# Box attention and its neighbours: straight programs instead of loops, and a new order of three steps

## The chip, the cores and the metric

The kernel runs on one core of one Trainium2 chip. The metric is the device time of one execution in microseconds. Engines are TensorE (PE in the profile, its weight loads PEld), VectorE (DVE), ScalarE (ACT), GpSimd (POOL) and SyncE (SP), which issues the DMAs. Each runs its own program in order and waits for the others on semaphores.

## The reference, cut to what matters

The model is four layers of attention and feed-forward on x of shape (128, 64, 128). The change lies in all attentions but acts most on that of the third layer, whose scores carry a gate computed from boxes:

```python
emb = box_relational_embedding(boxes)          # log of differences and ratios of boxes, sin and cos
g = relu(einsum('bnmd,hd->bhnm', emb, Wg) + bg)
q, k, v = heads(queries @ Wq.T + bq), heads(keys @ Wk.T + bk), heads(values @ Wv.T + bv)   # 16 heads of 64
a = einsum('bhqd,bhkd->bhqk', q, k) / sqrt(64)
mn = softmax(log(clip(g, 1e-06)) + a)
out = einsum('bhqk,bhkd->bqhd', mn, v).reshape(b, nq, H * 64)
return out @ Wo.T + bo                         # added to x, whose layernorm was the queries
```

## The kernel before, in words

x stays in SBUF as 64 tiles of 128 tokens (two sequences each). The stages follow each other: l0x (attention), l0f, l1x (attention, which also projects the keys and values of the third layer and stores them), l1f, l2x (box attention), l2f, l3x and l3a (attentions), l3e (experts). A barrier ends each stage.

The five attentions are software pipelines over the 64 tiles. Every engine has a function `step(far, ahead, a, b, ...)` that issues its instructions for several tiles at once, `far` two tiles ahead of `a`, `d` three behind it. `run_steps` (L280) repeats it: the first eight tiles and the last eight are written out as straight code, and tiles 8 to 55 are a loop of six rounds of eight steps on each engine, in which tile numbers, addresses and semaphore values are registers. In l0x, l3x and l3a the DMA queue has a loop of its own, which the change doesn't touch.

In l2x (L1540 to L2053) the order of the calls in `step` is the order on the engine.

- TensorE: `score` (L1975, 64 matmuls), `gate` (L1958, L1963), `project_queries` (L1933, in two halves), `turn_probs` (L1949), `put_out` (L2029), `attend` (L1991), `turn_inputs` (L2003, after it waited for `tile_done` of the output), `turn_boxes` (L2012, L2014, after it waited for `boxes_spread`).
- VectorE: `maxima` (L1773), `shift` (L1781), `statistics` (L1745), `keep_queries(a, 0)` (L1767, the eviction of the first half), `normalize(ahead)` (L1761), `keep_queries(a, 1)`, `floor(ahead)` (L1788, L1790), `whole_turns(a)` (L1796, L1799), `gate(b)` (L1809), `add_output(d)` (L1827), `moments` and `add_eps`, `sums` (L1816), `invert` (L1822, the reciprocal).
- POOL: `relate(ahead)` (three products, L1677, L1682, L1686), `fraction(a)` (L1695), `spread_boxes(far)` (the query boxes copied by L1668, the key boxes multiplied by L1670), `rstd_of(far)` (L1662), `divide(b)` (L1701).
- ACT: `exponentials` (L1884), `keep_turned` (L1889, two evictions), `sines` (L1879), `keep_attended` (L1895), `keep_inputs` (L1864), `keep_spread` (L1869), `logs` (L1874). Three functions need their table loaded each step.
- SP loads the keys and values of a tile four tiles ahead, 512 KB each.

`floor` waits for the third product of `relate`, `fraction` for `whole_turns`, `divide` for `invert`, `relate` runs behind `divide` on POOL.

Of the kernel before, what the change touches and what calls it, by code (L numbers as in the profile page):

```python
# [18 lines left out]
P = 128  # L19
# [13 lines left out]
def bcast(ap, dims):  # L33

    return bass.AP(ap.tensor, ap.offset, [list(ap.ap[0])] + [list(d) for d in dims])
# [27 lines left out]
class Phase:  # L63
# [11 lines left out]
    def sem(self, label):  # L75
        self.sems.append(self.nc.alloc_semaphore(f"{self.name}_{label}"))
        return self.sems[-1]
# [200 lines left out]


def run_steps(engine, tiles, parts, step, slots=RINGS):  # L280
    def step_at(n):
        step(*[Step(0, n + k, 0, slots) if 0 <= n + k < tiles else None for k in parts])

    for n in range(-max(parts), slots):
        step_at(n)
    with engine.Fori(0, (tiles - slots) // slots - 1) as i:
        base, rounds = engine.snap(i * slots), engine.snap(i * 16)
        for m in range(slots):
            step(*[Step(base, slots + m + k, rounds, slots) for k in parts])
    for n in range(tiles - slots, tiles - min(parts)):  # L290
        step_at(n)


def wait_tile(engine, semaphore, tile, lag=0):
# [1245 lines left out]
def box_attention_phase(nc, g, boxes, keys_in, values_in, wqT_in, bq, bv_in, woT_in, bo, wg, bg, constants):  # L1540
# [67 lines left out]
    keys_loaded, values_loaded = ([sem(f"{name}_loaded_{n}") for n in range(RINGS)] for name in ("keys", "values"))  # L1608
    stats_ready, mean_ready, var_eps_ready, rstd_ready, normed_ready = (
        sem(n) for n in ("stats_ready", "mean_ready", "var_eps_ready", "rstd_ready", "normed_ready"))  # L1610
    boxes_spread, boxes_turned, spread_ready = sem("boxes_spread"), sem("boxes_turned"), sem("spread_ready")
    inputs_turned, inputs_ready = sem("inputs_turned"), sem("inputs_ready")
    difference_ready, scaled_once, relation_ready, raised, floored_ready, logs_ready, turns_ready, rounded_ready, fraction_ready, embedding_ready = (
        sem(n) for n in ("difference_ready", "scaled_once", "relation_ready", "raised", "floored_ready", "logs_ready", "turns_ready", "rounded_ready",
# [11 lines left out]
    with nc.Block() as block:  # L1626
# [27 lines left out]
        @block.gpsimd  # L1654
        def _(pool):
            pool.wait_ge(weights_loaded, n_loads)
            pool.wait_ge(prepared, 1)

            def rstd_of(tile):
                s = tile.of(2)  # L1660
                wait_tile(pool, var_eps_ready, tile)
                nc.gpsimd.tensor_tensor(rstd[:, s:s + 1], var_eps[:, s:s + 1], g.minus_half[:, 0:1], ALU.pow).then_inc(rstd_ready, 1)  # L1662

            def spread_boxes(tile):
                s = tile.of(2)
                wait_tile(pool, boxes_turned, tile, 2)
                f = box_features[:, bass.ds(tile.t, 1), :, :].rearrange("p a m k -> p (a m k)")
                nc.gpsimd.tensor_copy(query_boxes[:, s, :, :].rearrange("p m (r k) -> p m r k", k=kinds),  # L1668
                                      bcast(f[:, 0:2 * kinds], [(kinds, 2), (0, P // kinds), (1, kinds)]))
                nc.gpsimd.tensor_tensor(key_boxes[:, s, :, :].rearrange("p m (r k) -> p m r k", k=kinds),  # L1670
                                        bcast(f[:, 2 * kinds:4 * kinds], [(kinds, 2), (0, P // kinds), (1, kinds)]),
                                        bcast(same_key[:, :], [(0, 2), (kinds, P // kinds), (1, kinds)]), ALU.mult).then_inc(boxes_spread, 1)

            def relate(tile):
                s = tile.of(2)
                wait_tile(pool, spread_ready, tile)
                nc.gpsimd.tensor_tensor(relation[:, s, 0, :].rearrange("p (c s n) -> p c s n", s=PAIR, n=SEQ),  # L1677
                                        bcast(spread[:, s, 0:P], [(0, blocks), (SEQ, PAIR), (1, SEQ)]),
                                        bcast(spread[:, s, 2 * P:2 * P + 8], [(1, blocks), (blocks, PAIR), (0, SEQ)]),
                                        ALU.subtract).then_inc(difference_ready, 1)  # L1680
                wait_tile(pool, difference_ready, tile)
                nc.gpsimd.tensor_tensor(relation[:, s, 1, :].rearrange("p (c n) -> p c n", n=P),  # L1682
                                        relation[:, s, 0, :].rearrange("p (c n) -> p c n", n=P),
                                        bcast(spread[:, s, P:2 * P], [(0, blocks), (1, P)]), ALU.mult).then_inc(scaled_once, 1)
                wait_tile(pool, scaled_once, tile)
                nc.gpsimd.tensor_tensor(relation[:, s, 0, :].rearrange("p (c s n) -> p c s n", s=PAIR, n=SEQ),  # L1686
                                        relation[:, s, 1, :].rearrange("p (c s n) -> p c s n", s=PAIR, n=SEQ),
                                        bcast(spread[:, s, 2 * P + 8:2 * P + 16], [(1, blocks), (blocks, PAIR), (0, SEQ)]),
                                        ALU.mult).then_inc(relation_ready, 1)

            def fraction(tile):
                s = tile.of(2)
                wait_tile(pool, rounded_ready, tile)
                wait_tile(pool, gates_ready, tile, 2)
                nc.gpsimd.tensor_tensor(embedding[:, s, :], relation[:, s, 0, :], relation[:, s, 1, :],  # L1695
                                        ALU.subtract).then_inc(fraction_ready, 1)

            def divide(tile):
                s = tile.of(2)
                wait_tile(pool, recip_ready, tile)  # L1700
                nc.gpsimd.tensor_tensor(probs[:, s, :].rearrange("p (j k) -> p j k", k=SEQ),  # L1701
                                        gated[:, s, :].rearrange("p (j k) -> p j k", k=SEQ),
                                        bcast(recip[:, s, :], [(1, HEADS), (0, SEQ)]), ALU.mult).then_inc(probs_ready, 1)

            def step(far, ahead, a, b, c, d):
                if ahead:
                    relate(ahead)
                if a:
                    fraction(a)
                if far:  # L1710
                    spread_boxes(far)
                    rstd_of(far)
                if b:
                    divide(b)

            run_steps(pool, tiles, parts, step)

        @block.vector
        def _(dve):
# [104 lines left out]
            def add_output(tile):  # L1824
                wait_tile(dve, output_ready, tile)
                row = tile_of(g, tile.t)
                nc.vector.tensor_tensor(row, row, out_bank, ALU.add).then_inc(tile_done, 1)  # L1827

            def step(far, ahead, a, b, c, d):
                if b:  # L1830
                    maxima(b)
                    shift(b)
                if far:
                    statistics(far)
                if a:
                    keep_queries(a, 0)
                if ahead:
                    normalize(ahead)
                if a:
                    keep_queries(a, 1)  # L1840
                if ahead:
                    floor(ahead)
                if a:
                    whole_turns(a)
                if b:
                    gate(b)
                if d:
                    add_output(d)
                if far:
                    moments(far)  # L1850
                    add_eps(far)
                if b:
                    sums(b)
                    invert(b)
# [2 lines left out]

        @block.scalar
        def _(act):
            def keep_inputs(tile):  # L1860
                s = tile.of(2)
                wait_tile(act, inputs_turned, tile)
                wait_tile(act, queries_projected[1], tile, 2)
                nc.scalar.copy(inputs_T[:, s, :], input_bank).then_inc(inputs_ready, 1)  # L1864

            def keep_spread(tile):
                wait_tile(act, boxes_turned, tile)
                wait_tile(act, relation_ready, tile, 2)
                nc.scalar.copy(spread[:, tile.of(2), :], spread_bank).then_inc(spread_ready, 1)  # L1869

            def logs(tile):
                s = tile.of(2)
# [25 lines left out]
            def step(far, ahead, a, b, c, d):  # L1898
                if b:
                    exponentials(b)  # L1900
                if c:
                    keep_turned(c, 0)
                    keep_turned(c, 1)
                if a:
                    sines(a)
                if c:
                    keep_attended(c, 0)
                    keep_attended(c, 1)
                if ahead:
                    keep_inputs(ahead)  # L1910
                if far:
                    keep_spread(far)
                if ahead:
                    logs(ahead)
# [4 lines left out]
        def _(pe):  # L1919
# [85 lines left out]
            def turn_boxes(tile, projected):  # L2005
# [1 line left out]
                if projected:  # L2007
                    wait_tile(pe, queries_ready[1], projected)
                wait_tile(pe, spread_ready, tile, 1)
                wait_tile(pe, boxes_spread, tile)  # L2010
                for m in range(2):
                    nc.tensor.transpose(spread_bank[:, P * m:P * m + P], query_boxes[:, s, m, :], g.ident[:, :])  # L2012
                for m in range(2):
# [1179 lines left out]
```

## Time and profile before

| | |
|---|---|
| median of three runs | 4378.15 us (4376.51 to 4379.44) |
| profiled execution | 4375.71 us, of which its span 4373.6 |
| busy in the span | PE 3053.0 us (70%), DVE 2797.5 (64%), ACT 2046.2 (47%), POOL 1892.6 (43%) |
| mean granted clock of TensorE | 0.832 |

In the rows below times are microseconds from the start of the span unless marked ns; L1773 is line 1773 of the kernel. The end of a matmul is modelled. "Issue" is time in which an engine waited for nothing that the profile shows.

### The profile page before, as it was taken

The page shows a single profiled execution, that of the slowest core. Times are in us where ns is not written, and L with a number is a line of the kernel's source. Part 1 is how long each engine was busy: PE and PEld are TensorE (multiplying, and loading weights), DVE is VectorE, ACT ScalarE, POOL GpSimd, SP SyncE. Part 2 cuts the span into 40 slices and gives each one's busy share as a digit, 9 for nine tenths or more (in the row PEclk, how much of TensorE's full clock was granted, in tenths as well). Part 3 has the DMA queues.
Part 4 walks back from the last instruction along what each step waited for, and adds up shares of the span by engine and source line. Part 5 has one row for each costly group of instructions (what it writes and reads, how often), then busy time and mean ns, then how long its engine had stood idle before and what let it go on. Part 6 is the DMA issues. An engine that isn't in the chain of part 4 may idle for free. (4 is left out here: it accounts for less than half of the span.)

```text
span 4373.6 us, 89948 instructions
## 1 busy us (share of the span) xinstructions
PE 3053.0 (70%) x31028; PEld 2385.4 (55%) x31028; DVE 2797.5 (64%) x7665; ACT 2046.2 (47%) x4483; POOL 1892.6 (43%) x1853
## 2 busy tenths in 40 slices
PE   5998179999521126999999601994999399932995
PEld 4776046666411115888888600773777277732553
DVE  4776866666567766888888520225776677765555
ACT  3674045555234444767777300442666166611331
POOL 3664111111111105766667256553665366557442
PEclk9998589999655557999999655996999599955997
DMA  3000033333499703323222111223000000011225
GB/s 73 13 11 6 0 112 129 123 128 124 95 194 154 84 0 100 94 86 95 90 89 89 45 37 50 74 70 96 13 12 5 3 1 0 1 66 47 63 66 152
DMA packets 276071, 294.09 MB, mean 67 GB/s; under 512 B 40918, under 2 KB 227162, under 8 KB 275290
## 3 DMA queue, kind: packets, MB, share of 16 engines
q1 hardware_dynamic: 250842, 251.81, 23.5%
q0 software_dynamic: 16640, 34.37, 2.3%
q10 hardware_dynamic: 8320, 4.19, 0.3%
q8 instruction: 184, 3.01, 0.3%
q14 instruction: 85, 0.70, 0.1%
HBM read 133.14 MB, written 157.16 MB: 66 GB/s over the span
## 5 line engine op out<-in xcount | busy, mean ns | idle before, releaser
L1258 POOL TENSOR_TENSOR l1x_rstd<-l1x_var_eps,minus_half 128x1 f32<-128x1 f32 x64 | 37.0, 578 | 509.8 <-DVE l1x_var_eps L1458 509.7
L1115 PE MATMUL l1f_psum<-ident_bf,l1f_hidden_ints 128*128 128x128 bf16 x256 | 30.2, 311 | 291.1 <-DVE l1f_hidden_ints L1060 291.1
L2876 POOL DMA_INDIRECT regions_out<-l3e_answers,l3e_answer_row x136 | 134.8, 991 | 156.5 <-DVE l3e_answers L3008 153.2
L1115 PEld LDWEIGHTS l1f_psum<-ident_bf,l1f_hidden_ints 128*128 128x128 bf16 x256 | 26.0, 145 | 300.4 <-DVE l1f_hidden_ints L1060 300.4
L411 POOL TENSOR_TENSOR l3a_probs<-l3a_probs,l3a_negmax 128x1024 f32<-128x1024 f32 x64 | 121.6, 1900 | 137.3 <-DVE l3a_negmax L629 137.3
L411 POOL TENSOR_TENSOR l3x_probs<-l3x_probs,l3x_negmax 128x1024 f32<-128x1024 f32 x64 | 121.6, 1900 | 135.4 <-DVE l3x_negmax L629 135.4
L411 POOL TENSOR_TENSOR l0x_probs<-l0x_probs,l0x_negmax 128x1024 f32<-128x1024 f32 x64 | 121.6, 1900 | 135.3 <-DVE l0x_negmax L629 135.3
L2477 POOL DMA_INDIRECT rows_out<-l2f_answers,l2f_answer_row x128 | 122.5, 957 | 130.8 <-DVE l2f_answers L2575 83.1
L1695 POOL TENSOR_TENSOR l2x_embedding<-l2x_relation 128x512 f32<-128x512 f32 x64 | 81.4, 1272 | 211.2 <-DVE l2x_relation L1799 211.2
L2921 PE MATMUL l3e_psum<-l3e_w_in,l3e_rows_T 128*128 x272 | 155.1, 652 | 19.7 <-issue 13.4
L2960 ACT ACTIVATE l3e_rows_T<-l3e_psum,l3e_ln_shift,l3e_ln_scale 128x128 f32<-128x128 f32 x136 | 62.2, 457 | 205.0 <-PE l3e_psum L2914 205.0
L2471 POOL DMA_INDIRECT rows_in<-l2f_send,l2f_row_to x128 | 122.8, 959 | 73.4 <-issue 73.4
L1343 PEld LDWEIGHTS l1x_psum<-values_block,l1x_probs_T 128*128 128x128 f32 x1024 | 123.6, 198 | 53.2 <-issue 53.2
L1421 ACT COPY l1x_next_values<-l1x_psum 128x512 f32<-128x512 f32 x128 | 74.9, 585 | 165.6 <-PE l1x_psum L1332 165.6
L2552 ACT ACTIVATE l2f_hidden_buf<-l2f_psum,l2f_fc_bias 128x512 f32<-128x512 f32 x128 | 87.9, 687 | 135.6 <-PE l2f_psum L2517 135.6
L2509 PE MATMUL l2f_psum<-ident,l2f_rows 128*128 128x128 f32 x128 | 19.7, 278 | 186.0 <-DMA l2f_rows<-rows_in 186.0
L1773 DVE TENSOR_REDUCE l2x_negmax<-l2x_psum 128x16 f32<-128x1024 f32 x64 | 78.4, 1225 | 104.0 <-PE l2x_psum L1975 103.9
L2707 POOL DMA_INDIRECT regions_in<-l3e_send,l3e_row_to x128 | 125.4, 979 | 43.2 <-issue 33.4
L2572 DVE TENSOR_TENSOR l2f_route_T<-l2f_psum,l2f_fc_bias 128x512 f32<-128x512 f32 x32 | 22.1, 692 | 190.2 <-PE l2f_psum L2526 190.2
L2996 DVE TENSOR_TENSOR l3e_hidden_buf<-l3e_act_buf,l3e_psum 128x256 f32<-128x256 f32 x136 | 57.3, 421 | 132.8 <-ACT l3e_act_buf L2970 117.2
L1332 PE MATMUL l1x_psum<-l1x_wvT,l1x_context_T 128*64 128x512 f32 x512 | 137.9, 618 | 1.0 <-DVE l1x_next_keys L1484 1.0
L483 PEld LDWEIGHTS l0x_psum<-values_block,l0x_probs_T 128*128 128x128 f32 x1024 | 122.5, 196 | 29.6 <-ACT l0x_probs_T L553 29.5
(510 smaller groups left out, 11348.5 us busy)
## 6 DMA issues: line engine op xcount, KB each, us to landing
regions_in<-zeros SPq DMA_DIRECT2D x1, 33800.0 KB, 256.8
next_keys<-l1x_next_keys SPq DMA_DIRECT2D x64, 512.0 KB, 2.6
next_values<-l1x_next_values SPq DMA_DIRECT2D x64, 512.0 KB, 2.8
l2x_keys_T<-next_keys SPq DMA_DIRECT2D x64, 512.0 KB, 3.7
l2x_values<-next_values SPq DMA_DIRECT2D x64, 512.0 KB, 3.6
l3e_rows<-regions_in SPq DMA_DIRECT2D x136, 65.0 KB
rows_in<-zeros SPq DMA_DIRECT2D x1, 8320.0 KB, 59.7
l2f_rows<-rows_in SPq DMA_DIRECT2D x32, 260.0 KB, 2.6
```

Source lines behind the costliest of these rows:

```text
L411: nc.gpsimd.tensor_tensor(probs[:, s, :].rearrange("p (h k) -> p h k", k=SEQ), probs[:, s, :].rearrange("p (h k) -> p h k", k=SEQ), bcast( ...
L483: last = nc.tensor.matmul(attend_bank[:, 36 * c:36 * c + 36], probs_T[:, tile.of(2), P * c:P * c + P], values_block[:, tile.slot, :, c, :, ...
L1332: last = nc.tensor.matmul(next_banks[q][SEQ * h:SEQ * h + SEQ, :], context_T[:, tile.of(2), SEQ * q:SEQ * q + SEQ], wvT[:, 512 * h:512 * h ...
L1343: last = nc.tensor.matmul(attend_bank[:, 36 * c:36 * c + 36], probs_T[:, tile.of(2), P * c:P * c + P], values_block[:, tile.slot, :, c, :, ...
L1695: nc.gpsimd.tensor_tensor(embedding[:, s, :], relation[:, s, 0, :], relation[:, s, 1, :], ALU.subtract).then_inc(fraction_ready, 1)
L1773: nc.vector.tensor_reduce(negmax[:, s, :].rearrange("p (b j) -> p b j", j=pairs), score_banks.rearrange("p b (j k) -> p b j k", k=SEQ), X, ...
L2471: pool.indirect_dma_start(rows_in[:, :], bass.IndirectOffsetOnAxis(row_to[:, j, t:t + 1], 0), send[:, t, j, :], None).then_inc(rows_sent, 16)
L2477: pool.indirect_dma_start(rows_out[:, :], bass.IndirectOffsetOnAxis(answer_row[:, n % BUFS, s:s + 1], 0), answers[:, n % BUFS, s, :], None ...
L2552: nc.scalar.activation(hidden_buf[:, n % 2, c, :], raw_bank[c], ACT.Relu, bias=fc1_bias[:, n // per_expert, c:c + 1]).then_inc(hidden_read ...
L2707: pool.indirect_dma_start(rows_in[:, :], bass.IndirectOffsetOnAxis(row_to[:, m % SENT, j, s:s + 1], 0), send[:, m % SENT, s, j, :], None). ...
L2876: pool.indirect_dma_start(rows_out[:, :], bass.IndirectOffsetOnAxis(answer_row[:, b, :], 0), answers[:, b, :], None).then_inc(answers_sent ...
L2921: nc.tensor.matmul(psum[:, i % 2, :], rows_T[:, i % 2, :], w12_in[:, bass.ds(experts[i], 1), :].rearrange("p a h -> p (a h)"), start=True, ...
```

## The change

`run_steps` writes out all 64 tiles as straight code. In l2x the query boxes are spread by ACT, between the evictions of the turned probabilities and the sine, with a semaphore of their own; ACT waits once for the prepared constants. VectorE does both query evictions before `normalize`, and adds the output before the gate.

```diff
 def run_steps(engine, tiles, parts, step, slots=RINGS):
-    def step_at(n):
+    for n in range(-max(parts), tiles - min(parts)):
         step(*[Step(0, n + k, 0, slots) if 0 <= n + k < tiles else None for k in parts])
-
-    for n in range(-max(parts), slots):
-        step_at(n)
-    with engine.Fori(0, (tiles - slots) // slots - 1) as i:
-        base, rounds = engine.snap(i * slots), engine.snap(i * 16)
-        for m in range(slots):
-            step(*[Step(base, slots + m + k, rounds, slots) for k in parts])
-    for n in range(tiles - slots, tiles - min(parts)):
-        step_at(n)
...
-            def spread_boxes(tile):
+            def spread_keys(tile):
                 s = tile.of(2)
                 wait_tile(pool, boxes_turned, tile, 2)
                 f = box_features[:, bass.ds(tile.t, 1), :, :].rearrange("p a m k -> p (a m k)")
-                nc.gpsimd.tensor_copy(query_boxes[:, s, :, :].rearrange("p m (r k) -> p m r k", k=kinds),
-                                      bcast(f[:, 0:2 * kinds], [(kinds, 2), (0, P // kinds), (1, kinds)]))
...
                 if a:
                     keep_queries(a, 0)
+                    keep_queries(a, 1)
                 if ahead:
                     normalize(ahead)
-                if a:
-                    keep_queries(a, 1)
-                if ahead:
                     floor(ahead)
                 if a:
                     whole_turns(a)
+                if d:
+                    add_output(d)
                 if b:
                     gate(b)
-                if d:
-                    add_output(d)
...
         def _(act):
+            act.wait_ge(prepared, 1)
...
+            def spread_queries(tile):
+                wait_tile(act, boxes_turned, tile, 2)
+                f = box_features[:, bass.ds(tile.t, 1), :, :].rearrange("p a m k -> p (a m k)")
+                nc.scalar.copy(query_boxes[:, tile.of(2), :, :].rearrange("p m (r k) -> p m r k", k=kinds),
+                               bcast(f[:, 0:2 * kinds], [(kinds, 2), (0, P // kinds), (1, kinds)])).then_inc(query_boxes_ready, 1)
...
                     keep_turned(c, 1)
+                if far:
+                    spread_queries(far)
                 if a:
                     sines(a)
...
-                wait_tile(pe, boxes_spread, tile)
+                wait_tile(pe, query_boxes_ready, tile)
+                wait_tile(pe, key_boxes_ready, tile)
```

## Rows read from the trace of the kernel before

**Rows 1.** One line's instructions (l2x maxima): durations, count, first and last start; two stretches.
```profile
L1773 DVE TENSOR_REDUCE l2x_negmax<-l2x_psum x11: 1224/1225/1225, 1719.3 to 1832.3; 128x16 f32<-128x1024 f32 x11
...
L1773 DVE TENSOR_REDUCE l2x_negmax<-l2x_psum x56: 1224/1225/1226, 1753.2 to 2401.6; 128x16 f32<-128x1024 f32 x56
```

**Rows 2.** Waits of TensorE in l2x: us in total, times, longest us.
```profile
PE l2x_psum L2012 <- POOL l2x_key_boxes L1670: 52.3, 59, 6.2
PE l2x_psum L1975 <- issue: 18.6, 5, 4.0
```

**Rows 3.** The same line's instructions around one turn of the loop.
```profile
L1773 DVE TENSOR_REDUCE l2x_negmax<-l2x_psum x3: 1224/1225/1225, 1832.3 to 1859.7; 128x16 f32<-128x1024 f32 x3
```

**Rows 4.** Stretch behind that turn: length, PE busy, granted clock, DMA share, GB/s.
```profile
1856.00:1866.00 10.00, 8.38 (x98) 0.50 0.18 54
```

**Rows 5.** Timeline of one l2x step: start, duration, engine, line; in brackets idle before, releaser.
```profile
2014.78 2.05 PE L1933 MATMUL l2x_psum<-l2x_inputs_T,l2x_wqT 128*128 128x128 f32 x16
...
2016.55 1.06 POOL L1686 TENSOR_TENSOR l2x_relation<-l2x_relation,l2x_spread 128x512 f32<-128x512 f32 x1
...
2016.58 1.17 DVE L1761 SCALAR_TENSOR_TENSOR l2x_normed<-x_resident,l2x_mean_var,l2x_rstd 128x128 f32<-128x128 f32 x1
...
2017.60 2.00 PE L2029 MATMUL l2x_psum<-l2x_woT,l2x_attended_T 128*128 128x128 f32 x16
2017.68 0.68 DVE L1767 TENSOR_TENSOR l2x_queries_T<-l2x_psum,l2x_bq 128x512 f32<-128x512 f32 x1
2018.28 0.47 DVE L1788 TENSOR_SCALAR l2x_relation<-l2x_relation,l2x_floor_phase 128x512 f32<-128x512 f32 x1
...
2019.91 0.43 DVE L1799 TENSOR_SCALAR l2x_relation<-l2x_relation 128x512 f32<-128x512 f32 x1
...
2020.42 1.27 POOL L1695 TENSOR_TENSOR l2x_embedding<-l2x_relation 128x512 f32<-128x512 f32 x1 [2.81 <-DVE l2x_relation L1799]
...
2021.63 0.40 POOL L1668 COPY l2x_query_boxes<-l2x_box_features 128x256 f32 x1
...
2021.72 0.63 ACT L1879 ACTIVATE l2x_embedding<-l2x_embedding 128x512 f32<-128x512 f32 x1 [2.04 <-POOL l2x_embedding L1695]
...
2021.78 0.33 PE L2003 MATMUL l2x_psum<-ident,l2x_normed 128*128 128x128 f32 x1 [0.17 <-DVE x_resident L1827]
...
2021.98 0.62 POOL L1670 TENSOR_TENSOR l2x_key_boxes<-l2x_box_features,l2x_same_key 128x256 f32<-128x256 f32 x1
...
2022.66 0.44 PE L2012 MATMUL l2x_psum<-ident,l2x_query_boxes 128*128 128x128 f32 x2 [0.55 <-POOL l2x_key_boxes L1670]
...
2023.18 0.25 DVE L1822 RECIPROCAL l2x_recip<-l2x_total 128x16 f32<-128x16 f32 x1
...
2023.37 1.16 PE L1975 MATMUL l2x_psum<-l2x_keys_T,l2x_queries_T 64*64 64x64 f32 x64
...
2023.51 1.90 POOL L1701 TENSOR_TENSOR l2x_probs<-l2x_gated,l2x_recip 128x1024 f32<-128x1024 f32 x1 [0.41 <-DVE l2x_recip L1822]
```

**Rows 6.** All 64 normalises of l2x: shortest, median and longest in ns.
```profile
L1761 DVE SCALAR_TENSOR_TENSOR l2x_normed<-x_resident,l2x_mean_var,l2x_rstd x64: 341/1164/1181, 1663.8 to 2404.9; 128x128 f32<-128x128 f32 x64
```

**Rows 7.** Fetches (packets, MB, share): straight l0x (358 to 400), straight l2x (2340 to 2400).
```profile
q8 instruction: 4, 0.07, 0.6%
...
q8 instruction: 8, 0.13, 0.9%
```

**Rows 8.** Maxima of l1x inside its loop and at its straight end.
```profile
L1469 DVE TENSOR_REDUCE l1x_negmax<-l1x_psum x43: 1223/1225/1227, 702.2 to 1071.7; 128x16 f32<-128x1024 f32 x43
...
L1469 DVE TENSOR_REDUCE l1x_negmax<-l1x_psum x8: 1223/1225/1226, 1063.0 to 1123.9; 128x16 f32<-128x1024 f32 x8
```

**Rows 9.** Score evictions of l0x inside its loop and at its straight end.
```profile
L617 DVE TENSOR_TENSOR l0x_probs<-l0x_psum,l0x_mask_add x47: 1224/1224/1226, 97.7 to 351.1; 128x1024 f32<-128x1024 f32 x47
...
L617 DVE TENSOR_TENSOR l0x_probs<-l0x_psum,l0x_mask_add x9: 1224/1225/1225, 356.6 to 400.5; 128x1024 f32<-128x1024 f32 x9
```

**Rows 10.** Groups by line: count, busy us, mean ns, idle before: an ACT copy of this size.
```profile
L548 ACT COPY l0x_inputs_T<-l0x_psum 128x256 f32<-128x256 f32 x64 | 23.8, 372 | 3.2 <-PE l0x_psum L439 1.7
```

More of the change, by code:

```diff
@@ L1610, in box_attention_phase @@
         sem(n) for n in ("stats_ready", "mean_ready", "var_eps_ready", "rstd_ready", "normed_ready"))
-    boxes_spread, boxes_turned, spread_ready = sem("boxes_spread"), sem("boxes_turned"), sem("spread_ready")
+    query_boxes_ready, key_boxes_ready, boxes_turned, spread_ready = (
+        sem(n) for n in ("query_boxes_ready", "key_boxes_ready", "boxes_turned", "spread_ready"))
     inputs_turned, inputs_ready = sem("inputs_turned"), sem("inputs_ready")
@@ L1667, in spread_boxes @@
                 f = box_features[:, bass.ds(tile.t, 1), :, :].rearrange("p a m k -> p (a m k)")
-                nc.gpsimd.tensor_copy(query_boxes[:, s, :, :].rearrange("p m (r k) -> p m r k", k=kinds),
-                                      bcast(f[:, 0:2 * kinds], [(kinds, 2), (0, P // kinds), (1, kinds)]))
                 nc.gpsimd.tensor_tensor(key_boxes[:, s, :, :].rearrange("p m (r k) -> p m r k", k=kinds),
                                         bcast(f[:, 2 * kinds:4 * kinds], [(kinds, 2), (0, P // kinds), (1, kinds)]),
-                                        bcast(same_key[:, :], [(0, 2), (kinds, P // kinds), (1, kinds)]), ALU.mult).then_inc(boxes_spread, 1)
+                                        bcast(same_key[:, :], [(0, 2), (kinds, P // kinds), (1, kinds)]), ALU.mult).then_inc(key_boxes_ready, 1)
             def relate(tile):
@@ L1710, in step @@
                 if far:
-                    spread_boxes(far)
+                    spread_keys(far)
                     rstd_of(far)
```

## The prediction

> **What bounds the kernel now.** I read the pace of each attention first, from the first and last start of one VectorE line in a stretch, then who kept TensorE waiting, and then one step of the box attention (l2x) instruction by instruction. The 0.2% used below is about what a measurement of this kernel can tell from no change (8.8 us).
>
> In l2x one tile costs 11.30 us while nothing interrupts (11 starts of L1773, 1719.3 to 1832.3, ten steps), but 56 starts from 1753.2 to 2401.6 take 648.4 us, which is 26 us more than 55 such steps [rows 1]. The waits of TensorE say where: five times it stood 3.7 us before L1975 for "issue", that is for nothing that the profile shows, 18.6 us in all [rows 2]. A loop of eight tiles that covers tiles 8 to 55 goes round five times, and around one of these three starts lie 27.4 us apart, 1832.3 to 1859.7, where two steps are 22.6 [rows 3]. So this is the turn of TensorE's own loop, where its next instructions are not there yet. The granted clock then stands at 0.50, its lower level of 1.2 GHz [rows 4]; before it had been at 2.4 GHz, with the engine idle only for that gap between. This makes the gap dearer: 26/5 = 5.2 us a turn.
>
> The other 11.3 us are a cycle that I followed backwards. TensorE stops at L2012 for POOL's key boxes (0.55 us) and at L2003 for VectorE's output (0.17) [rows 5]; over the stage the first makes 52.3 us in 59 stops, one of them of 6.2 [rows 2]. Without the two it would step in 11.31 - 0.72 = 10.59 us. The key boxes come behind `fraction` and the query copy on POOL, `fraction` behind `whole_turns` on VectorE, and that behind a normalise (L1761) of 1.17 us [rows 5]. The same normalise can take 0.34 us; 1.16 is the median of 64 [rows 6]. In the step it starts 0.03 us behind POOL's third `relate` product (L1686, 2016.55 to 2017.61) and ends 0.14 us behind it [rows 5]: VectorE stands there until POOL's instruction is over. So 0.8 us of VectorE are lost in each step, in the very chain that TensorE waits for.
>
> **The change part by part.**
>
> *Straight programs, l2x.* The turns of the loop go. Straight stretches exist in this trace: the first eight tiles and the last eight of each stage. In l2x they run without the issue stop, with eight 16 KB fetches of instructions in 60 us under full key and value loads; in l0x with four in 42 us [rows 7]. So I take 0 for fetching and book the whole 26 us. Bounds: a stop can come back as dear as a turn (5.2 us each); a gain beyond 26 us has no row.
>
> *Straight programs, the others.* l1x: 43 starts from 702.2 to 1071.7 inside the loop, 8.80 us a step; 8 starts, 1063.0 to 1123.9, behind it, 8.70 [rows 8]. Straight steps for 48 tiles: 48 x 0.10 = 4.6 us. l0x: 253.4/46 = 5.51 us inside, 43.9/8 = 5.49 behind [rows 9]; 48 x 0.01 to 0.02, and l3x and l3a are the same function. I take 0.8 us for the three together, between 0 and 2.9 (48 x 0.02 x 3).
>
> *Normalise behind the query evictions.* `keep_queries(a, 1)` needs the second half of TensorE's projection, whose end is 2014.78 + 2.05 = 2016.83 [rows 5]. It would wait some 0.3 us at its new place; behind it on VectorE are normalise and floor, and floor needs L1686 anyway, which ends at 2017.61. So this wait is covered, and 0.69 us of work now lies in time in which VectorE stood. Floor starts right behind the held normalise, 0.07 us after L1686 as `keep_queries` does now (2017.68), instead of 2018.28: 0.60 us earlier [rows 5]. Normalise's reader L2003 comes 3.9 us later, so nobody waits for it. If the cover were gone (L1686 over earlier), the wait would cost up to those 0.3 us a step.
>
> The Trainium skill (SBUF — State Buffer, section SBUF: two separate sides) calls the port that VectorE's two-input instructions share with POOL an exclusive lock: who starts first holds it for the whole instruction. The trace agrees for POOL first (the 1.17 us). With normalise first, POOL would stand instead, and the sum would be that of the second rival.
>
> *ACT spreads the query boxes.* POOL loses the copy: key boxes start at its 2021.63 instead of 2021.98, 0.35 us earlier [rows 5]. ACT gains a copy of 128x256. No row has this one; the nearest are ACT's 0.372 us for a copy of that size out of PSUM and POOL's own 0.40 [rows 10, 5]. I take 0.37, between 0 and 1.3, since any of these lie in the 2.04 us in which ACT waits for `fraction` [rows 5]; beyond 2.04 it would delay the sine. It waits for the box turn of two tiles earlier, long done. Queued behind it are the sine and the evictions of attended; TensorE needs its result at L2012, over 2 us later. ACT's and TensorE's added waits have nothing late behind them.
>
> *Output ahead of the gate.* TensorE's 0.17 us at L2003 goes. VectorE could now wait there for `put_out`, with gate, sums and the reciprocal behind it; how near it comes is worked out next.
>
> *The new cycle.* Call W the end of `whole_turns`. POOL: fraction W + 0.08, key boxes end 0.08 + 1.21 + 0.62 = W + 1.91; L2012 at W + 1.96; scores at W + 2.67 (2023.37 - 2022.66); `put_out` ends at 2017.60 + 2.00 = 2019.60, which is 7.54 us after that step's scores start (2023.37 less one step of 11.31), so at W + 10.21. VectorE comes to the output at the next W. Its own cycle runs through POOL: floor to the end of the reciprocal 2018.28 to 2023.43, 5.15 us; 0.08 to the divide; divide and three `relate` products 5.41 (the divide of one step earlier, 2023.51 - 11.31 = 2012.20, to 2017.61); 0.07 to floor. Sum 10.71 us [rows 5]. So the step is 10.71, TensorE with its 10.59 waits 0.12 at L2012, and `put_out` is ready 0.5 us before VectorE asks. What ends last is then divide and `relate` on POOL with VectorE's floor to reciprocal.
>
> *Sum.* From 1719.3 to 2401.6 are 58 steps, 682.3 us [rows 1]; 58 x 10.71 = 621.2. That is 61.1 us less, of which 26 from the turns and 35 from the shorter step. With 4.6 for l1x and 0.8: 66.5 us. The profiled execution took 4375.71 us, of which its span is 4373.6 and 2.1 lie round it; it would come to 4309.2. The median of the three runs shown, 4378.15, lies 2.4 us above it; against that, 4311.6.
>
> **The rivals.**
> 1. *TensorE sets the step.* If the POOL cycle is 0.1 us shorter than I add up (its handovers are read at one step), TensorE's 10.59 counts: 58 x 0.12 = 7 us more, 4304.6. Speaking for it: the two differ by 1%.
> 2. *Normalise gets ahead of POOL.* If VectorE reaches it before L1686 starts, that product waits for normalise's 0.34 us, on the chain that now decides: 10.71 + 0.34 = 11.05, 58 x 0.34 = 20 us less gain, 4331. Against it: by the terms above normalise arrives at W + 8.0 (scores at 2.67, projection done 4.77 later, one eviction of 0.6) and L1686 starts at W + 7.5 (reciprocal done at 3.09, 0.08, then 4.35 of divide and two products), so 0.5 us would have to be wrong. The lock as the Trainium skill tells it (SBUF — State Buffer, above) has this side too; no row here shows it.
> 3. *The shorter step doesn't come.* If the order finds another lock at 11.3 us, as the present one is held by 0.03 us, the straight programs alone are left: 4378.15 - 31.4 = 4346.7. For it: the present lock holds in most of the 64 tiles [rows 6]; against it: its cause is removed by order, not by chance.
> 4. *The stops move instead of going.* If straight code in l2x has five stops of its own, 26 us return: 4337.6.
> 5. *Slower: straight programs outrun their fetch.* Five engines then stream what four stages now loop over. Each stop costs up to 5.2 us; from 13 of them (66.5/5.2) the gain is gone, and from 15 it is slower by over 0.2%. One at every eight tiles in the five stages would be 40, 208 us less 66.5: about 4520. For it: the fetches are new to the loops of four stages. Against it: the straight stretches show none [rows 7, 9]. The Trainium skill (Runtime: NRT & Kernel Launch, section Instruction fetch mechanics) gives TensorE a buffer of 2048 instructions refilled in blocks of 16 KiB: by that the smaller loops needed no fetch and now will, but a crossing of blocks is called mostly hidden, which leaves this chance small.
> That the loops remain is no case: the diff removes the only branch of `run_steps`.
>
> **How the numbers follow.** Forecast (10.6 to 10.85 us a step, turns gone) 0.63, its own range 4304 to 4320; rival 1 0.10, rival 2 0.08, rival 3 0.06, rival 4 0.06, rival 5 0.05; 0.02 for mixes near no change. I predict 4311.6. A range of 4298 to 4338 takes in rivals 1, 2 and 4, with 0.1 us a step below rival 1, and leaves out rivals 3 and 5 and the mixes: 0.13. Faster by over 0.2% 0.93, within 0.02, slower 0.05.
>
> **What would show it.** Starts of L1773 evenly 10.7 us apart, with no issue wait of 3.7 us before the score matmuls and the clock at 2.4 GHz throughout l2x; normalise some 0.7 us long, ending just behind L1686, with floor right behind it; TensorE's wait for key boxes near 0.1 us and none for the output; the query copy inside ACT's wait for `fraction`; l1x steps of 8.70. Wrong would be issue waits in any straight attention, VectorE waiting at the output for `put_out`, or steps of 11 us and more.

## The result, and the profile after

The changed kernel takes 4310.92 us (median of four runs, 4307.79 to 4315.45) against 4377.74 for the kernel before: a ratio of 0.9848 with a 95% interval of 0.9831 to 0.9865. The profiled execution took 4311.95 us, its span 4310.2.

Starts of the l2x maxima, then of the l1x maxima inside the pipeline (duration shortest, median, longest; first and last start), in the kernel after:

```profile
L1763 DVE TENSOR_REDUCE l2x_negmax<-l2x_psum x64: 1223/1224/1226, 1679.1 to 2354.9; 128x16 f32<-128x1024 f32 x64
...
L1763 DVE TENSOR_REDUCE l2x_negmax<-l2x_psum x56: 1223/1224/1226, 1703.7 to 2293.0; 128x16 f32<-128x1024 f32 x56
...
L1460 DVE TENSOR_REDUCE l1x_negmax<-l1x_psum x42: 1224/1225/1226, 700.2 to 1057.3; 128x16 f32<-128x1024 f32 x42
```

l2x steps are even now: 55 of them take 589.3 us, 10.71 each, where the kernel before had 56 starts over 648.4 [rows 1]. In l1x 41 steps take 357.1 us, 8.71 each, where the loop had 8.80 [rows 8].

TensorE's and VectorE's waits in the middle of l2x, 1700 to 2300 us of the kernel after (us in total, times, longest):

```profile
PE l2x_psum L2011 <- POOL l2x_key_boxes L1660: 12.7, 55, 1.0
```
```profile
DVE l2x_negmax L1763 <- PE l2x_psum L1973: 49.9, 56, 1.1
DVE l2x_queries_T L1757 <- PE l2x_psum L1931: 11.3, 56, 0.2
```

TensorE waits only for the key boxes, 12.7/55 = 0.23 us a step; its waits for the output [rows 5] and for "issue" [rows 2] are gone. VectorE waits 0.20 us for the second half of the projection. The clock over most of l2x (length; busy of each engine; granted clock; DMA share; GB/s), and the fetch queue on the page (packets, MB, share):

```profile
1700.00:2350.00 650.00, 636.39 (x11768) 575.92 (x11765) 572.96 (x1088) 543.12 (x788) 458.80 (x422) 1.00 0.32 98
```
```profile
q8 instruction: 251, 4.11, 0.4%
```

The clock is at its upper level, 2.4 GHz, throughout. The straight programs fetch more, 251 packets on this queue for 184 of the kernel before, and nothing waits for them. In l2x, though, the loop had fetched as much: in 60 us inside it, between two turns (1880 to 1940 of the kernel before), come the eight packets that [rows 7] show in 60 us of straight code. The second line is the first stop at a turn, 1853.83 to 1857.62, with one packet in it:

```profile
q8 instruction: 8, 0.13, 0.8%
```
```profile
q8 instruction: 1, 0.02, 1.9%
```

Each of the five stops holds one such packet, which fits an engine that is short of its next block of instructions, and writing the loop out adds no fetches here. The packets that are new lie in the other four attentions.

One l2x step of the kernel after (start, duration, engine, line; in brackets the idle time before and its releaser):

```profile
2002.84 1.90 POOL L1691 TENSOR_TENSOR l2x_probs<-l2x_gated,l2x_recip 128x1024 f32<-128x1024 f32 x1 [0.76 <-DVE l2x_recip L1812]
...
2007.20 1.06 POOL L1676 TENSOR_TENSOR l2x_relation<-l2x_relation,l2x_spread 128x512 f32<-128x512 f32 x1
2007.23 0.69 DVE L1757 TENSOR_TENSOR l2x_queries_T<-l2x_psum,l2x_bq 128x512 f32<-128x512 f32 x1 [0.20 <-PE l2x_psum L1931]
...
2007.84 0.56 DVE L1751 SCALAR_TENSOR_TENSOR l2x_normed<-x_resident,l2x_mean_var,l2x_rstd 128x128 f32<-128x128 f32 x1
2007.97 2.00 PE L2028 MATMUL l2x_psum<-l2x_woT,l2x_attended_T 128*128 128x128 f32 x16
2008.33 0.47 DVE L1778 TENSOR_SCALAR l2x_relation<-l2x_relation,l2x_floor_phase 128x512 f32<-128x512 f32 x1
2008.63 0.42 ACT L1864 COPY l2x_query_boxes<-l2x_box_features 128x256 f32<-128x256 f32 x1
...
2010.30 0.28 DVE L1817 TENSOR_TENSOR x_resident<-x_resident,l2x_psum 128x128 f32<-128x128 f32 x1
...
2011.77 0.63 ACT L1875 ACTIVATE l2x_embedding<-l2x_embedding 128x512 f32<-128x512 f32 x1 [1.43 <-POOL l2x_embedding L1685]
...
2012.46 0.41 PE L2011 MATMUL l2x_psum<-ident,l2x_query_boxes 128*128 128x128 f32 x2 [0.22 <-POOL l2x_key_boxes L1660]
...
2013.23 0.25 DVE L1812 RECIPROCAL l2x_recip<-l2x_total 128x16 f32<-128x16 f32 x1
```

Read as a cycle (each engine hands over to the next): divide to the end of the third product 2002.84 to 2008.26, 5.42 us; 0.07 to floor; floor to the end of the reciprocal 2008.33 to 2013.48, 5.15; 0.08 to the next divide. That is 10.72, the step that is measured. Normalise is 0.56 us long and still ends 0.14 behind the product, as in [rows 5], but starts 0.64 into it; floor runs 0.07 behind the product. The query copy (0.42) lies in ACT's idle time, of which 1.43 us are left of 2.04. `put_out` ends at 2009.97, the output starts at 2010.30.

By stretches of the two profiled spans, before to after: l2x (first to last maxima) 737.5 to 675.9, 61.6 less; l1x 546.4 to 541.8, 4.6 less; l0x and l3x 0.4 and 0.3 less; l3a 347.7 to 344.1. Stretches that the change doesn't touch took 7.8 us more together (from l3x to l3a 3.2, l1f 1.4, l2f 0.9, l3e 2.3). Together that is 62.7 of the span's 63.4 us.

### The profile page after: what moved, and what is told of

Read it like the earlier page. It is cut to its first block and busy times, and to the rows that moved or that the text cites. A ratio compares the mean times of both kernels' runs of the same rounds, so it can differ in the third digit from the quotient of the medians.

```text
span 4310.2 us, 87171 instructions
## 1 busy us (share of the span) xinstructions
PE 3035.0 (70%) x31028; PEld 2377.0 (55%) x31028; DVE 2774.4 (64%) x7665; ACT 2059.7 (48%) x4547; POOL 1871.0 (43%) x1789
## 5 line engine op out<-in xcount | busy, mean ns | idle before, releaser
L1691 POOL TENSOR_TENSOR l2x_probs<-l2x_gated,l2x_recip 128x1024 f32<-128x1024 f32 x64 | 121.7, 1901 | 56.6 <-DVE l2x_recip L1812 56.6
L474 PEld LDWEIGHTS l3x_psum<-values_block,l3x_probs_T 128*128 128x128 f32 x1024 | 122.5, 196 | 29.1 <-ACT l3x_probs_T L544 29.0
```

Source lines behind the costliest of these rows:

```text
L474: last = nc.tensor.matmul(attend_bank[:, 36 * c:36 * c + 36], probs_T[:, tile.of(2), P * c:P * c + P], values_block[:, tile.slot, :, c, :, ...
```

## The experiments

The theory is the prediction's: loop turns and a cycle that is shorter because normalise leaves POOL's product and the key boxes come earlier, each with its size. The rivals are other owners of each gain, and other causes of the hold. Below, "58 steps" are the fourth to the 61st interval of the l2x maxima, 682.3 us in the kernel before and 621.6 after. Before ran at 4374.73 us beside e1 to e4, 4377.3 beside e5 to e8, 4378.66 beside e9 to e11.

**e1_straight_only**: the kernel before with the new `run_steps` alone.

```diff
 def run_steps(engine, tiles, parts, step, slots=RINGS):
-    def step_at(n):
+    for n in range(-max(parts), tiles - min(parts)):
         step(*[Step(0, n + k, 0, slots) if 0 <= n + k < tiles else None for k in parts])
...
```


> The straight programs alone, l2x in the order of before. Theory (two separate gains): no issue wait before the score matmuls of l2x, its steps stay at 11.31 us with normalise held behind POOL's third product; l1x steps 8.71; about 31 us less than before, near 4346. Rival (the loops held the old order in its lock): the step of l2x falls below 11 us without any reordering, and the time goes towards 4311. Rival (stops move into straight code): issue waits remain, under 10 us gained.

Measured: 4341.68 us, ratio 0.9920 (0.9900 to 0.9941); 58 steps 656.0 us, all of 11.31; l1x steps 8.71. Normalise is held as before. Timeline of e1:

```profile
2021.64 1.06 POOL L1677 TENSOR_TENSOR l2x_relation<-l2x_relation,l2x_spread 128x512 f32<-128x512 f32 x1
2021.75 1.10 DVE L1752 SCALAR_TENSOR_TENSOR l2x_normed<-x_resident,l2x_mean_var,l2x_rstd 128x128 f32<-128x128 f32 x1
```

So the straight programs are worth 26.3 us in l2x, the term of 26, and 4.8 in l1x (546.4 to 541.6).

**e2_order_only**: the three l2x edits with the loops of before.

```diff
 def run_steps(engine, tiles, parts, step, slots=RINGS):
-    for n in range(-max(parts), tiles - min(parts)):
+    def step_at(n):
         step(*[Step(0, n + k, 0, slots) if 0 <= n + k < tiles else None for k in parts])
...
+    with engine.Fori(0, (tiles - slots) // slots - 1) as i:
...
```


> The three edits of l2x, with the loops kept. Theory: steps between two turns 10.71 us, five turns with an issue wait of some 3.7 us and the lower clock behind each, some 5 us a turn; about 35 us less than before, near 4343. Rival (a turn of the loop hides the shorter step, or the shorter step the turn): a gain under 20 or over 50 us.

Measured: 4351.55 us, 0.9943 (0.9925 to 0.9960); steps of 10.715 between the turns, 58 steps 654.9 us. TensorE's waits in e2:

```profile
PE l2x_psum L2020 <- POOL l2x_key_boxes L1669: 29.5, 57, 5.9
...
PE l2x_psum L1982 <- issue: 22.3, 5, 4.8
```

The median falls by 23.2 us, not by the expected 35. The five stops are back, 4.5 us each where they were 3.7 [rows 2]. With 58 steps of 10.715 the turns cost 654.9 - 621.5 = 33.4 us, 6.7 a turn: dearer beside the shorter step than the 5.2 of the kernel before. Its profiled execution lost another 4 us at the start of l0x, where no edit made them (last section).

**e5_tensor_straight**: the kernel before, with TensorE's l2x program alone straight; all others keep their loops.

```diff
-            run_steps(pe, tiles, parts, step)
+            run_straight(pe, tiles, parts, step)
```


> The kernel before, with TensorE's program of l2x alone written out straight; all other engines and stages keep their loops. Theory (the turn's cost is TensorE's own missing instructions): no issue wait before the score matmuls, no step over 12 us, about 26 us less than before, near 4349. Rival (every engine's turn costs, TensorE only waits longest): steps of 13 us or more remain at the turns, under 10 us gained.

Measured: 4349.22 us, 0.9937 (0.9922 to 0.9952); 58 steps 656.1 us. TensorE's longest entries in e5 from 1640 to 2445 us, the stretch round l2x:

```profile
PE l2x_psum L2017 <- POOL l2x_key_boxes L1675: 60.1, 64, 6.2
PE l2f_psum L2281 <- DVE l2f_send L2261: 25.7, 3, 22.0
```

No issue entry at the score matmuls is left. 26.2 us (682.3 less 656.1) come from one engine's program, and e1 has 656.0: the stops are TensorE's own, and the loops of the others cost nothing in l2x. The fetch queue brought 176 packets for 184: straight, TensorE fetches less in l2x than with its loop.

**e3_straight_spread**: straight programs and ACT's query boxes, VectorE in the order of before.

```diff
                     keep_queries(a, 0)
-                    keep_queries(a, 1)
                 if ahead:
                     normalize(ahead)
+                if a:
+                    keep_queries(a, 1)
...
-                if d:
-                    add_output(d)
                 if b:
                     gate(b)
+                if d:
+                    add_output(d)
```


> Straight programs and the query boxes on ACT; VectorE keeps the order of before. Key boxes come 0.35 us earlier, so TensorE and VectorE run ahead of POOL and normalise arrives before POOL's third product. Theory A (normalise then slips in ahead and costs POOL nothing): 10.7 us a step, near 4311. Theory B (normalise takes the port first and POOL's third product waits for its 0.34 us): about 11.0 us a step, near 4330. Theory C (the lock stays): 11.31 us a step, near 4346.

Measured: 4310.98 us, 0.9847 (0.9829 to 0.9866); 58 steps 620.0 us, of 10.69. The same time as the whole change, as theory A has it. Timeline of e3:

```profile
2005.73 1.28 POOL L1672 TENSOR_TENSOR l2x_relation<-l2x_relation,l2x_spread 128x512 f32<-128x512 f32 x1
...
2006.84 0.34 DVE L1751 SCALAR_TENSOR_TENSOR l2x_normed<-x_resident,l2x_mean_var,l2x_rstd 128x128 f32<-128x128 f32 x1
2007.08 1.06 POOL L1676 TENSOR_TENSOR l2x_relation<-l2x_relation,l2x_spread 128x512 f32<-128x512 f32 x1
2007.12 0.69 DVE L1757 TENSOR_TENSOR l2x_queries_T<-l2x_psum,l2x_bq 128x512 f32<-128x512 f32 x1
2008.17 0.48 DVE L1778 TENSOR_SCALAR l2x_relation<-l2x_relation,l2x_floor_phase 128x512 f32<-128x512 f32 x1 [0.36 <-POOL l2x_relation L1676]
```

In e1 normalise began 0.11 us behind the third product's start; here it begins 0.24 ahead of it. That is a shift of 0.35 us, the time by which the query copy had put the key boxes off on POOL [rows 5]. It runs in 0.34 us, and the product starts 0.07 behind the second one, as in the kernel after: POOL loses nothing by it. Normalise does start under the second product, with 0.17 us of that left, and is not lengthened. Floor then waits for POOL anyway.

**e4_straight_norm**: straight programs and the move of normalise alone.

```diff
                     keep_queries(a, 0)
-                if ahead:
-                    normalize(ahead)
-                if a:
                     keep_queries(a, 1)
                 if ahead:
+                    normalize(ahead)
                     floor(ahead)
```


> Straight programs and normalise behind both query evictions; POOL keeps the query copy, the output stays behind the gate. Theory: floor 0.6 us earlier, and then the way through TensorE is the longer one (scores to the second eviction, normalise, floor, whole turns, fraction, copy, key boxes: 4.77 + 0.05 + 0.60 + 0.27 + 2.06 + 3.02): 10.77 us a step, near 4315. Rival (the move of normalise alone does little, the copy is what counts): above 11.1 us a step, near 4335 or more.

Measured: 4318.53 us, 0.9866 (0.9847 to 0.9884); 58 steps 628.9 us, of 10.84. Timeline of e4, and in a second fence TensorE's wait in it from 1700 to 2300:

```profile
2000.21 1.06 POOL L1677 TENSOR_TENSOR l2x_relation<-l2x_relation,l2x_spread 128x512 f32<-128x512 f32 x1
...
2001.22 0.34 DVE L1752 SCALAR_TENSOR_TENSOR l2x_normed<-x_resident,l2x_mean_var,l2x_rstd 128x128 f32<-128x128 f32 x1
```
```profile
PE l2x_psum L2001 <- POOL l2x_key_boxes L1661: 20.2, 56, 1.3
```

Normalise now starts 0.05 us before the end of the product and is not held. TensorE's wait for the key boxes, 0.36 us a step, is what keeps e4 above the change's 0.23. TensorE's wait for the output is gone too, with the output still behind the gate.

**e9_straight_out**: e1 and the output ahead of the gate, alone.

```diff
-                if b:
-                    gate(b)
                 if d:
                     add_output(d)
+                if b:
+                    gate(b)
```


> Straight programs, and of the edits of l2x the output ahead of the gate alone. Theory: TensorE's short wait for the output goes, but its next wait, for the key boxes, grows by as much: steps stay at 11.31 us, near 4342. Rival (the output held TensorE's chain): some 0.17 us a step less, near 4332.

Measured: 4343.61 us in one run; 58 steps 656.3 us, as e1's 656.0. Alone it brings nothing: key boxes still come 0.8 us late (43.0 us in 53 waits).

**e6_one_input**: e1, with the normalise written so that its only tensor input is x, mean and rstd being scalars of a partition.

```diff
-                nc.vector.scalar_tensor_tensor(normed[:, s, :], tile_of(g, tile.t), mean_var[:, s, 0:1], bcast(rstd[:, s:s + 1], [(0, P)]),
-                                               ALU.subtract, ALU.mult).then_inc(normed_ready, 1)
+                nc.vector.tensor_scalar(normed[:, s, :], tile_of(g, tile.t), mean_var[:, s, 0:1], rstd[:, s:s + 1],
+                                        ALU.subtract, ALU.mult).then_inc(normed_ready, 1)
```


> Straight programs, order of before, query copy on POOL; only the normalise of l2x is written with two scalars per partition, so that it reads one tensor from SBUF instead of two. Theory (the hold comes from its second SBUF input): normalise 0.34 us throughout, steps near 10.7 us, near 4312. Rival (any such instruction is held by a running POOL product): normalise stays near 1.1 us and the step at 11.31, near 4342.

Measured: 4339.9 us, 0.9919 (0.9904 to 0.9934); 58 steps 652.3 us. Timeline of e6:

```profile
2006.58 1.06 POOL L1677 TENSOR_TENSOR l2x_relation<-l2x_relation,l2x_spread 128x512 f32<-128x512 f32 x1
2006.68 1.04 DVE L1752 TENSOR_SCALAR l2x_normed<-x_resident,l2x_mean_var,l2x_rstd 128x128 f32<-128x128 f32 x1
```

The theory missed: the form with one input is held as well, 1.04 us, ending 0.08 behind the product. Free, it takes 0.34 us like the other form (the shortest of the 64 takes 335 ns).

**e10_straight_short**: e1, with the third product on a quarter of its columns.

```diff
-                nc.gpsimd.tensor_tensor(relation[:, s, 0, :].rearrange("p (c s n) -> p c s n", s=PAIR, n=SEQ),
+                nc.gpsimd.tensor_tensor(relation[:, s, 0, 0:P].rearrange("p (c s n) -> p c s n", s=PAIR, n=SEQ),
...
```


> Straight programs, order of before, with POOL's third product cut to a quarter of its columns, which leaves out part of the relation. Theory (normalise stands until POOL's running product is over): it ends some 0.15 us behind the short product, so it takes 0.34 to 0.5 us instead of 1.1, and the step falls to about 10.6 us. Rival (its length has nothing to do with that product): it stays near 1.1 us and the step above 11.2.

Measured: 4310.53 us in one run; 58 steps 618.1 us, of 10.66. Timeline of e10:

```profile
2005.25 0.40 POOL L1677 TENSOR_TENSOR l2x_relation<-l2x_relation,l2x_spread 128x128 f32<-128x128 f32 x1
2005.34 0.46 DVE L1752 SCALAR_TENSOR_TENSOR l2x_normed<-x_resident,l2x_mean_var,l2x_rstd 128x128 f32<-128x128 f32 x1
```

Normalise starts as early in the product as in e1 and ends 0.15 us behind it, as there: its length follows POOL's instruction. The product became 0.66 us shorter and the step 0.65.

**e7_short_third**: the kernel after with the same short product.

> The changed kernel, with POOL's third product of l2x cut to a quarter of its columns, which leaves out part of the relation. Theory (POOL's divide and products with VectorE's floor to reciprocal set the step): about 0.7 us come off that cycle, TensorE's own 10.59 us remain, so the step falls from 10.72 to about 10.6 us, some 7 us less than the changed kernel. Rival (TensorE or another way sets it already): steps stay at 10.7 us.

Measured: 4298.39 us, 0.9820 (0.9805 to 0.9835); 58 steps 609.2 us, of 10.50. TensorE has no listed wait from 1700 to 2300 and is busy for 599.85 of the 600 us. Two of its groups there, the output and the query boxes (last column: idle time before them, us, over the whole stretch):

```profile
L2028 PE MATMUL l2x_psum<-l2x_woT,l2x_attended_T 128*128 128x128 f32 x912 | 114.1, 278 | 0.0
...
L2011 PE MATMUL l2x_psum<-ident,l2x_query_boxes 128*128 128x128 f32 x114 | 23.4, 287 | 0.2
```

POOL's cycle lost 0.66 us and the step only 0.22: so TensorE sets it at 10.50, and POOL with VectorE had set it in the kernel after.

**e8_moments_early**: the kernel after, with `moments` and `add_eps` taken out of the floor-to-reciprocal chain.

```diff
                     statistics(far)
+                    moments(far)
+                    add_eps(far)
                 if a:
                     keep_queries(a, 0)
...
-                if far:
-                    moments(far)
-                    add_eps(far)
```


> The changed kernel, with VectorE's moments and the addition of eps moved from behind the gate to the place before the query evictions, where VectorE waits anyway. Theory: 0.28 us leave the cycle of floor to reciprocal, which falls to 10.43, so TensorE's 10.59 us count: steps of about 10.6, some 7 us less than the changed kernel, near 4304. Rival (the evictions come later and floor with them): steps of 10.72 us or more.

Measured: 4304.12 us (five runs), 0.9836 (0.9823 to 0.9850); 58 steps 612.5 us, of 10.56. Timeline of e8, and in a second fence TensorE's only wait in it from 1700 to 2300:

```profile
2010.28 1.07 POOL L1676 TENSOR_TENSOR l2x_relation<-l2x_relation,l2x_spread 128x512 f32<-128x512 f32 x1
...
2011.13 0.36 DVE L1751 SCALAR_TENSOR_TENSOR l2x_normed<-x_resident,l2x_mean_var,l2x_rstd 128x128 f32<-128x128 f32 x1
2011.42 0.47 DVE L1778 TENSOR_SCALAR l2x_relation<-l2x_relation,l2x_floor_phase 128x512 f32<-128x512 f32 x1
```
```profile
PE l2x_psum L2010 <- POOL l2x_key_boxes L1660: 0.2, 1, 0.2
```

TensorE's listed wait is all but gone without any work left out: it is busy for 596.74 of the 600 us, so some 0.06 us a step are still idle, which is what parts 10.56 from the 10.50 of e7. What holds TensorE there was not followed. l2x is 9.1 us shorter than in the changed kernel, the best complete version here. The ratio intervals of the two overlap, so their run times alone don't show it; the steps of the two traces do, 10.70 to 10.73 in one and 10.55 to 10.67 in the other.

**e11_spread_moments**: the same move in e3, so without the normalise and output moves.

> Straight programs, query boxes on ACT, and the moments ahead of the query evictions; normalise stays between the two evictions and the output behind the gate. Theory (the spread alone already freed VectorE, the two moves of VectorE's order add nothing): steps of about 10.55 us, near 4304, as with all of them. Rival (with the moments in front, normalise falls behind the start of POOL's third product again): 11 us or more a step.

Measured: 4326.6 us, 0.9884 (0.9868 to 0.9901); 58 steps 639.5 us, of 11.03. Timeline of e11, and in a second fence TensorE's waits in it from 1700 to 2300:

```profile
2012.00 1.06 POOL L1676 TENSOR_TENSOR l2x_relation<-l2x_relation,l2x_spread 128x512 f32<-128x512 f32 x1
2012.38 0.83 DVE L1751 SCALAR_TENSOR_TENSOR l2x_normed<-x_resident,l2x_mean_var,l2x_rstd 128x128 f32<-128x128 f32 x1
```
```profile
PE l2x_psum L2012 <- POOL l2x_key_boxes L1660: 15.9, 54, 0.3
PE l2x_psum L2002 <- DVE x_resident L1817: 8.6, 53, 0.3
```

Here the theory missed and its rival held: the moved work delays normalise to 0.38 us behind the product's start, it is held again, and the output comes late too. The two moves that bring nothing in the change as it stands are what makes e8 possible.

## Why the prediction was right or wrong

- *The total.* 66.5 us were forecast and 66.8 came in the medians (4377.74 to 4310.92). That they agree to 0.3 us is luck: the four executions of the changed kernel lie up to 7.7 us apart, and in the profiled ones it was 63.8, as untouched stages gave back some 8 and l3a took 3.6, neither of them foreseen. What was forecast and not luck is the 61.1 us of l2x, where the 58 steps lost 60.7.
- *Straight programs, l2x: right, 26.3 for 26 us* (e1, and e5 for TensorE alone). But 26 and 35 are a split of convenience: beside the shorter step the turns are worth 33.4 (e2), and the edits with loops left in 27.4.
- *Fetching at nothing: right.* Rivals 4 and 5 fell: 67 packets more, none of them in l2x, and no stop. The Trainium skill (Runtime: NRT & Kernel Launch, Instruction fetch mechanics) has a taken branch out of the fetched window wait for a fetch, and straight crossings mostly hidden; the trace agrees with both: five stops of 3.7 us, one packet in each, in the kernel before and none in the straight kernels.
- *The others:* l1x 4.6 of 4.6, l0x and l3x 0.7 together; l3a's 3.6 is not from the edit (last section).
- *The new cycle: right as a whole,* 10.72 for 10.71, with the terms 5.42 + 0.07 + 5.15 + 0.08 and what ends last as forecast. e7 and e8 show it from both sides: a shorter POOL product or a shorter VectorE chain shortens the step, down to TensorE's own.
- *Which part brings it: wrong.* The step that failed is *Normalise behind the query evictions*, which booked 0.60 us to that move, and *Output ahead of the gate*, which booked TensorE's 0.17 to the other. ACT's spread, booked at 0.35 for the key boxes, does all of it alone: 58 steps of e1 (656.0 us) shrink by 36.0 with it (e3), by 27.1 with the normalise move (e4), by nothing with the output move (e9), and by 34.4 with all three. 36.0 and 27.1 don't add: either releases the same hold, and their sum would be a step of 10.22, under TensorE's own 10.50. Normalise started only 0.03 us into the product in [rows 5] and 0.11 in e1, so a shift of 0.35 to the front (e3) lets it out, and so does one eviction to the back (e4); e9's edit doesn't move it. Rival 3 had named those 0.03 us, and the parts were not worked out with it. The total stands all the same, since once normalise is released the cycle of POOL and VectorE is 10.7 us, by the spread alone (e3, 10.69) as by all three (10.72).
- *TensorE's own step: wrong by 0.09,* 10.50 (e7) for 10.59, so that it waits 0.23 at L2011 and not 0.12. Taking its two waits off one step was too little: where it had only the one wait, the step less the wait is 10.48 to 10.49 (e4, after, e3); in e11, with both, it is 11.03 - 0.29 - 0.16 = 10.58. Rival 1's gain was undersized by this: a shorter POOL cycle is worth 12.5 us, not 7.
- *Rival 2, normalise ahead of POOL at 0.34 us a step: didn't occur.* In the kernel after normalise comes 0.64 behind the product's start. In e3 it did start ahead, overlapped the product by 0.10, and cost POOL nothing to be seen. What a longer overlap would cost was not tried.
- *Smaller sizes:* normalise 0.56 us for 0.7, the projection's wait 0.20 for 0.3, `put_out` ready 0.33 ahead for 0.5, the copy 0.42 for 0.37; all in covered time, as forecast.
- *The hold itself.* That it is POOL's instruction that holds normalise is shown by e10. The Trainium skill (SBUF — State Buffer, SBUF: two separate sides) lets VectorE instructions with two SBUF inputs, or in a two-port mode, compete with POOL for an exclusive port; the trace agrees for normalise, and the query eviction, with one input in PSUM, keeps its 0.69 us beside the product in e3. Why the one-input form of e6 is held stays open: in which mode it ran, no run shows.

## What to carry to other kernels

Cost a new cycle as a whole, from the handovers, and then each edit alone with the other engines' phases shifted by it: edits that release the same hold don't add. Before writing a part down as useful or useless, look by how much the two instructions overlap at their start; a hold that hangs on a tenth of a microsecond can fall to one small shift (e3) and come back with the next (e11). Where a loop's turn starves one engine, write out that engine's program first: it alone gave 26.2 us (e5). Look first whether the loop fetches instructions round after round: that of l2x did and paid at each turn, while l1x lost some 0.1 us a step and no stop.

## What the runs showed that was not expected

**A held instruction ends at a fixed distance behind its holder.** Normalise takes 0.34 us when free, but when held it ends 0.14 to 0.15 us behind POOL's instruction (before, after, e1, e8, e10, e11), so that its recorded length is only the rest of POOL's instruction and this end. That fits e3 and e4: with 0.17 and 0.05 us of a product left, 0.34 us reach further than 0.15 behind it, and no hold is seen.

**The start of an attention has two outcomes.** Stretches of 6 us at the start of l0x in e3 (length, PE, PEld, DVE, ACT, POOL busy, granted clock, DMA share, GB/s):

```profile
60.00:66.00 6.00, 3.31 (x35) 2.21 (x35) 4.96 (x9) 3.66 (x11) 4.25 (x4) 1.00 0.10 25
66.00:72.00 6.00, 6.00 (x32) 5.40 (x40) 1.97 (x8) 3.22 (x8) 3.41 (x3) 0.51 0.01 1
```

The same stretches in the kernel after:

```profile
60.00:66.00 6.00, 3.38 (x35) 2.28 (x36) 4.96 (x10) 3.57 (x11) 4.09 (x4) 1.00 0.10 25
66.00:72.00 6.00, 6.00 (x59) 4.97 (x59) 4.49 (x14) 4.67 (x12) 3.41 (x3) 1.00 0.01 1
```

TensorE had been idle for some 2.7 and 2.6 of the first 6 us, yet only in e3 did the clock fall to its lower level, 1.2 GHz, with 32 matmuls done in the next 6 us for 59. That l0x takes 349.9 us and not 345.6. e2, e4 and e10 show the same in l0x or l3a, and so does l3a of the kernel before, which is the 3.6 us above. It is some 4 us a time that no edit made; which way a start falls was not settled.
